# Two normalisations' rows turned by DMA quarters and VectorE blocks instead of TensorE transposes

## The edit

Per batch, x's normalised rows are now written by GpSimd, one batch earlier, stored to DRAM, and loaded back in four quarters of 128 columns, each into 32 partitions. VectorE turns the quarters in 32x32 blocks into an order of rows that the query and gate weights are permuted to match on the host. x2's normalised rows, which were stored already, are loaded and turned the same way, through the same buffer. x gets a third input buffer. TensorE's transposes of both tensors go, except those of x2 for the last two batches; with them goes ScalarE's copy of the transposed x2. The gate moves behind the keys on TensorE.

```diff
+    xn_quarters = xn_rows.rearrange("(b g l) (a c) -> b a l g c", g=GROUPS * TILES, l=DK, a=GROUPS)
+    xn2_quarters = xn2_rows[0:TOKENS, :].rearrange("(b g l) (a c) -> b a l g c", g=GROUPS * TILES, l=DK, a=GROUPS)
...
+        quarters = sb("quarters", [P, TILES * GROUPS, P])
+        x_turned = xn.rearrange("p t (c i) -> p (t c) i", i=SEQ)
+        ordered = quarters.rearrange("p (t g) c -> p t (g c)", t=TILES)
...
+            need(eng, xn_ready, b - 2)
+            need(eng, xbo_ready, (b - 2) * TILES)
             settle(eng)
-            eng.dma_start(xin[:, b % 2, :, :], x_rows[b]).then_inc(x_loaded[b % 2], 16)
...
+                def store_xn(b):
+                    sp.wait_ge(xn_ready, b + 1)
+                    settle(sp)
+                    sp.dma_start(xn_out[b], xn[:, :, :]).then_inc(xn_stored, 16)
+                def load_quarters(source, done):
+                    settle(sp)
+                    for a in range(GROUPS):
+                        sp.dma_start(quarters[a * DK:(a + 1) * DK, :, :], source[a]).then_inc(done, 16)
+                def quarters_x(b):
+                    sp.wait_ge(xn_stored, 16 * (b + 1))
+                    need(sp, x2t_ready, (b - 2) * TILES)
+                    load_quarters(xn_quarters[b], x_quartered)
+                def quarters_x2(b):
+                    sp.wait_ge(xn2_stored, 16 * (b + 1))
+                    sp.wait_ge(xt_full, (b + 3) * TILES)
+                    load_quarters(xn2_quarters[b], x2_quartered)
...
+                for n in range(BATCH):
+                    g = n * DC
+                    if has(n + 1):
+                        store_xn(n + 1)
+                    if has(n - 2):
+                        quarters_x2(n - 2)
+                    move(g, (0, 1))
+                    if has(n + 1):
+                        quarters_x(n + 1)
+                    move(g, (2, 3))
+                    move(g + 2, range(GROUPS))
...
+                def normalise_x(b):
+                    pool.wait_ge(ln1_rstd, b + 1)
+                    need(pool, xt_split, b * TILES)
+                    settle(pool)
+                    for t in range(TILES):
+                        last = nc.gpsimd.tensor_scalar(xn[:, t, :], xin[:, b % 3, t, :], moments[:, 0, t, 0:1],
+                                                       rstd[:, 0, t:t + 1], ALU.subtract, ALU.mult)
+                    last.then_inc(xn_ready, 1)
...
                 def step(n):
                     if n == -2:
                         root(0, 0, ln1_var, ln1_chain, ln1_rstd, xn_ready)
+                        normalise_x(0)
+                    if has(n + 1) and n >= 0:
+                        normalise_x(n + 1)
...
-                def x_hi(b, t):
-                    if t == 0:
+                def x_hi(b, i):
+                    if i == 0:
                         need(act, q_full, b * 2)
-                    act.wait_ge(xt_full, b * TILES + t + 1)
-                    nc.scalar.copy(xt[0][:, :, t * P:(t + 1) * P], bank_a[:, :].rearrange(
-                        "p (c i) -> p c i", c=DC)).then_inc(xt_hi_done, 1)
...
+                    nc.scalar.copy(xt[0][:, 2 * i:2 * i + 2, :], x_turned[:, 2 * i:2 * i + 2, :]).then_inc(
+                        xt_hi_done, 1)
...
-                        if r == 1 and proj and n >= 0:
-                            x_hi(n + 1, 1)
+                        if r >= 2 and proj and n >= 0:
+                            x_hi(n + 1, r - 2)
...
+                def turn_blocks(dst, i, done):
+                    for c in (2 * i, 2 * i + 1):
+                        last = nc.vector.transpose(dst[:, c, :].rearrange("p (g l) -> p g l", l=DK),
+                                                   quarters[:, :, c * DK:(c + 1) * DK])
+                    last.then_inc(done, 1)
+                def turn_x(b):
+                    dve.wait_ge(x_quartered, 16 * GROUPS * (b + 1))
+                    for i in range(2):
+                        turn_blocks(x_turned, i, xt_full)
+                def turn_x2(b):
+                    dve.wait_ge(x2_quartered, 16 * GROUPS * (b + 1))
+                    dve.wait_ge(x2_stored, 16 * (b + 1))
+                    for i in range(2):
+                        turn_blocks(x2t, i, x2t_ready)
...
-                def x_lo(b, t):
-                    dve.wait_ge(xt_hi_done, b * TILES + t + 1)
-                    nc.vector.tensor_tensor(xt[1][:, :, t * P:(t + 1) * P],
-                                            bank_a[:, :].rearrange("p (c i) -> p c i", c=DC),
-                                            xt[0][:, :, t * P:(t + 1) * P].bitcast(F32),
+                def x_lo(b, i):
+                    dve.wait_ge(xt_hi_done, b * 2 + i + 1)
+                    nc.vector.tensor_tensor(xt[1][:, 2 * i:2 * i + 2, :], x_turned[:, 2 * i:2 * i + 2, :],
+                                            xt[0][:, 2 * i:2 * i + 2, :].bitcast(F32),
                                             ALU.subtract).then_inc(xt_split, 1)
...
                     if heads:
                         scores(g)
-                    if proj and n >= 0:
-                        moments_x(n + 1)
+                    if has(n + 2) and n >= -1:
+                        moments_x(n + 2)
                     if heads:
                         invert(g * HPC + 2)
                     if has(n - 3):
                         record(n - 3)
                     if heads:
                         invert(g * HPC + 3)
-                    if proj and n >= 0:
-                        normalise_x(n + 1)
                     if heads:
                         for a in range(GROUPS):
                             turn(g, a)
+                    if late:
+                        turn_x2(n - 2)
+                    if heads:
                         scores(g + 1)
+                    if tail:
+                        attn_lo(g - 2)
+                        attn_lo(g - 1)
+                    if heads:
+                        invert(g * HPC + HPC + 2)
+                        invert(g * HPC + HPC + 3)
+                    if heads:
+                        scores(g + 2)
+                    if proj and n >= 0:
+                        turn_x(n + 1)
                     if late:
                         logits_out(n - 2)
                     if tail:
-                        attn_lo(g - 2)
-                        attn_lo(g - 1)
-                    if heads:
-                        invert(g * HPC + HPC + 2)
+                        x2_out(n - 1, 0)
                     if proj and n >= 0:
-                        x_lo(n + 1, 0)
-                    if heads:
-                        invert(g * HPC + HPC + 3)
-                    if heads:
-                        scores(g + 2)
-                    if proj and n >= 0:
-                        x_lo(n + 1, 1)
-                    if tail:
-                        x2_out(n - 1, 0)
+                        for i in range(2):
+                            x_lo(n + 1, i)
...
-                def x_turn(b, t):
-                    pe.wait_ge(xn_ready, b + 1)
-                    if t:
-                        pe.wait_ge(xt_split, b * TILES + 1)
-                    else:
-                        need(pe, logits_copied, b - 2)
-                        need(pe, xt_split, b * TILES)
-                    transposed(xn, t, xt_full)
...
+                        for m in range(DC):
+                            keys(n + 1, m)
+                    if late:
+                        gate(n - 2)
+                    if heads:
+                        score(g + 2)
                     if late:
                         gate_sum(n - 2)
-                    if proj:
-                        keys(n + 1, 0)
-                        keys(n + 1, 1)
-                        keys(n + 1, 2)
-                        if n >= 0:
-                            x_turn(n + 1, 0)
-                        keys(n + 1, 3)
...
-        "w_attn": rows_to_partitions(np.stack([got[w + n].T for n in "qkvo"]), DC),
+        "w_attn": np.concatenate([rows_to_blocks(got[w + "q"].T)[None],
+                                  rows_to_partitions(np.stack([got[w + n].T for n in "kvo"]), DC)]),
...
-        "w_gate": rows_to_partitions(got["L0_ffn_w_gate"], DC),
-        "c_fc": np.ascontiguousarray(got["L0_ffn_c_fc"].reshape(EXPERTS, GROUPS, DC, P // GROUPS, DFF).swapaxes(
-            2, 3).reshape(EXPERTS, P, DC, DFF)),
+        "w_gate": rows_to_blocks(got["L0_ffn_w_gate"]),
```

More of the change, by code:

```diff
@@ L69, in settle, with attention_block @@
     eng.nop(nofuse=True)
-def attention_block(nc, x, ctx_t, mask, w_attn, b_qk, b_v, b_o, w_gate, out, xn2_rows, table):
+def attention_block(nc, x, ctx_t, mask, w_attn, b_qk, b_v, b_o, w_gate, out, xn_rows, xn2_rows, table):
     from contextlib import ExitStack
@@ L179, in attention_block @@
         defaults_stored = sem("defaults_stored")
-        x_loaded = [sem(f"x_loaded{i}") for i in range(2)]
+        x_loaded = [sem(f"x_loaded{i}") for i in range(3)]
```

(60 more changed lines are left out.)

86 lines of the change are left out of this document (29 added, 57 removed).

## The computation

```
h   = layernorm(x)
q, k, v = h @ wq.T + bq, ctx @ wk.T + bk, ctx @ wv.T + bv
p   = softmax(where(mask, -1e9, q k.T / sqrt(32)))
x   = x + (p v) @ wo.T + bo
h2  = layernorm(x)
w, idx = top_k(softmax(h2 @ w_gate), 2)       # 8192 tokens, 8 experts
x   = x + sum_k w_k * (silu(a) * g) @ c_proj[idx_k]   # a, g = split(h2 @ c_fc[idx_k])
```

## Where the time went without the edit

| what | before |
| --- | --- |
| time, median of 3 runs (lowest, highest) | 2890.12 us (2889.22 to 2893.33) |
| profiled execution, its span | 2889.1 us |
| 500 to 1000 us (about 13 batches): TensorE busy | 496.63 us |
| the same stretch: VectorE, ScalarE, GpSimd busy | 424.02, 374.86, 372.41 us |
| the same stretch: granted clock, DMA share | 1.00, 0.41 |
| the same: VectorE idle until ScalarE's probs, ScalarE's xt_hi | 22.5, 19.1 us |
| the same: VectorE idle until GpSimd's probs, TensorE's scores, GpSimd's rstd | 11.9, 11.0, 2.6 us |

### Its profile

One profiled execution on the slowest core, in us unless ns is written; L12 is line 12 of the kernel. 1 busy time (PEld: TensorE's weight loads), 2 busy tenths in 40 slices (PEclk: granted clock), 3 DMA queues, 4 the chain that ended last, 5 costly groups with the idle time before them and its releaser, 6 DMA issues.

```text
span 2889.1 us, 53422 instructions
## 1 busy us (share of the span) xinstructions
PE 2802.3 (97%) x17712; PEld 2298.7 (80%) x17712; DVE 1560.4 (54%) x5032; ACT 1400.7 (48%) x3688; POOL 1266.0 (44%) x1920
## 2 busy tenths in 40 slices
PE   6999999999999999959999999999999999999997
PEld 5888887888888888737888888888888888888886
DVE  5788888888888888853333242333332422423331
ACT  5777777777777777733233232232332322323221
POOL 5677777777777777651121212122222212221211
PEclk9999999999999999969999999999999999999999
DMA  4353444444334444335343434444443434344312
GB/s 142 103 113 110 114 118 110 113 116 111 100 112 112 112 117 114 92 104 136 86 93 86 85 94 81 99 83 91 91 92 81 103 81 102 77 91 91 71 30 29
DMA packets 214728, 280.59 MB, mean 97 GB/s; under 512 B 38464, under 2 KB 126528, under 8 KB 212928
## 3 DMA queue, kind: packets, MB, share of 16 engines
q1 hardware_dynamic: 151392, 143.84, 19.2%
q0 software_dynamic: 32768, 67.26, 13.5%
q10 hardware_dynamic: 30304, 66.07, 6.9%
HBM read 109.53 MB, written 67.90 MB: 61 GB/s over the span
## 4 chain that ended last, share of the span: by engine, by line
PE 54%; DMA 1%; issue 0%; ACT 0%; POOL 0%; DVE 0%; SPq 0%; POOLq 0%
PE a_ps L1630 18%; PE g_ps L1630 18%; PE y_ps L1645 18%; DMA fc_raw<-in_c_fc 1%; DMA out<-y,recs 1%; DMA xg<-xn_rows,lists 0%; POOL xg L1423 0%; DMA lists<-table 0%; ACT fc_hi L1486 0%; POOL out L1471 0%; ACT L1526 0%; ACT y L1542 0%; DVE hidden L1593 0%; ACT act_part L1526 0%; SPq L1365 0%
## 5 line engine op out<-in xcount | busy, mean ns | idle before, releaser
L1471 POOL DMA_INDIRECT out<-y,recs x128 | 204.2, 1595 | 1189.0 <-ACT y L1542 863.8
L406 POOL TENSOR_SCALAR probs<-probs,row_inv 128x256 f32<-128x256 f32 x1024 | 498.8, 502 | 273.9 <-DVE row_inv L742 268.0
L1593 DVE TENSOR_TENSOR hidden<-act_part,g_ps 128x512 f32<-128x512 f32 x192 | 131.9, 687 | 893.7 <-ACT act_part L1526 893.7
L552 ACT ACTIVATE probs<-probs,low 128x256 f32<-128x256 f32 x1024 | 511.0, 502 | 185.3 <-DVE low L733 166.3
L733 DVE CUSTOM_DVE_ANT_0 probs<-scores_ps,mask_add,row_any 128x256 f32<-128x256 f32 x1024 | 429.2, 474 | 29.3 <-PE scores_ps L1097 26.9
L1630 PE MATMUL a_ps<-xe_hi,fc_hi 128*128 128x512 f32 x768 | 299.9, 390 | 5.6 <-DVE xe_lo L1549 2.9
L1645 PE MATMUL y_ps<-pj_hi,ht_hi 128*128 128x512 f32 x768 | 299.6, 390 | 0.7
L1630 PE MATMUL a_ps<-xe_lo,fc_hi 128*128 128x512 f32 x768 | 299.5, 390 | 0.0
L1630 PE MATMUL a_ps<-xe_hi,fc_lo 128*128 128x512 f32 x768 | 299.3, 390 | 0.0
L1645 PE MATMUL y_ps<-pj_hi,ht_lo 128*128 128x512 f32 x768 | 298.9, 389 | 0.0
L1630 PE MATMUL g_ps<-xe_lo,fc_hi 128*128 128x512 f32 x768 | 298.8, 389 | 0.0
(11 more groups left out here) (204 smaller groups left out, 6524.1 us busy)
## 6 DMA issues: line engine op xcount, KB each, us to landing
probs_m<-blocks SPq DMA_DIRECT2D x1024, 64.0 KB
x_quarters<-xg SPq DMA_DIRECT2D x496, 64.0 KB
fc_raw<-in_c_fc SPq DMA_DIRECT2D x24, 1024.0 KB, 5.8
out<-x_xn ACTq DMA_DIRECT2D x32, 512.0 KB, 2.8
xn_rows<-x_xn ACTq DMA_DIRECT2D x32, 512.0 KB, 4.9
cin<-in_ctx_t ACTq DMA_DIRECT2D x31, 512.0 KB, 5.8
xin<-in_x ACTq DMA_DIRECT2D x31, 512.0 KB, 4.3
pj_raw<-in_c_proj SPq DMA_DIRECT2D x8, 1536.0 KB, 6.6
```

The lines of the kernel that those rows point to most:

```text
L406: last = nc.gpsimd.tensor_scalar(probs[:, r, t, :], probs[:, r, t, :], row_inv[:, r, t:t + 1], 1.0, ALU.mult, ALU.mult)
L552: last = nc.scalar.activation(probs[:, r, t, :], probs[:, r, t, :], ACT.Exp, scale=-1.0, bias=low[:, r, t:t + 1], accum_out=row_sum[:, r, ...
L1471: nc.gpsimd.indirect_dma_start(out=out[:, :], out_offset=bass.IndirectOffsetOnAxis(ap=recs[:, i * CT + t, 0:1].bitcast(U32), axis=0), in_= ...
L1593: nc.vector.tensor_tensor(hidden[:, m % 2, :], act_part[:, m % 2, :], g_ps[m % 2][:, :], ALU.mult).then_inc(gated, 1)
```

## Measured

Slower: a run takes 5.8% more time than it did.

The changed kernel takes 3057.2 us (median of 8 runs, 3049.62 to 3059.4) against 2890.2 us before: 1.0575 times as long, 95% interval 1.0563 to 1.0587. That is 167 us more where 50 were forecast, and outside the range. The profiled execution has a span of 3051.0 us.

The account below looks back on a forecast made before the run. TensorE seemed to bound the attention stage, with VectorE right behind; on VectorE's loop 2.6 - 1.2 + 3.0 - 2.8 = +1.6 us per batch, +50 us over 31 batches, gave 2940 us, range 2865 to 3005 us.

Parts of the forecast that it names:

- That VectorE, not TensorE, would set the outcome: Attention stage: TensorE seems to bound it, but VectorE stands right behind, busy 32.3 of 38.1 us; its loop gains 1.6 us per batch.
- TensorE's saving of 1.8 us a batch: Attention stage: four groups of four transposes leave TensorE; if only TensorE counted, 31 batches would give back 56 us.
- +2.6 us of turns, -1.2 us of normalisation: VectorE, per batch: gains two turns of 1,024 elements per partition, 2.6 us, and loses one normalisation, 1.2 us.
- Waiting for x2's quarters, put at 1.5 us a batch: VectorE: quarters land some 12 us after the second normalisation, wanted after about 11; 1.5 us of waiting.
- Waiting for the second cast of x, put at 1.5 us a batch, against 1.5 us of the old wait given back: VectorE: x's second low half waits behind two ScalarE exponentials, about 1.5 us; the present cast wait, 1.5 us, is given back.
- New waits of 3.0 us, less 2.8 us given back: VectorE, per batch: quarters and second cast add 3.0 us; cast 1.5, scores 0.8 and less loaded ScalarE 0.5 return.
- the sum: VectorE's loop: 2.6 - 1.2 + 3.0 - 2.8 = +1.6 us per batch, +50 us over 31 batches.
- That GpSimd had room for the normalisation: GpSimd: the added normalisation has room, so no time was added for it.
- The strongest way to the other side: VectorE's idle gaps absorb the turns, quarters land in time, TensorE keeps the pace: about 2840 us; chance of faster 0.28.

## Review

### Why the prediction failed

**What made the kernel slower.** The largest part that runs show is the order of work: two reorderings that leave every operation in place gave back 82 of the 167 us together (2975.3 us).

The first is around x's new route. VectorE takes both low parts of x between the masks of the third and of the fourth head group, ahead of a reciprocal that GpSimd's scaling and the block turns need, and the second low part waits for a ScalarE cast that stands behind two further exponentials. The fourth group's masks come late, the last exponentials and the queries' copy behind them too, and TensorE stands for 2.5 us a batch and then mostly runs for about 4 us at or near half clock. With x by the new route and x2 as before the kernel took 2994.2 us (104 us more than before). The same kernel with only VectorE's order altered, the reciprocal and the routing ahead of and between the low parts, took 2920.9 us. In the full change the same order gave back 16 us alone and 26 once the second wait was out of the way.

The second is the gate's new place: its sum on TensorE waits for a ScalarE copy that stands behind the second group's exponentials and the keys' copies. One slot later it gave back 55 of the 167 us (3001.7 us).

Of the 85 us that stay with both reorderings, about 30 come with x's route (2920.9 us with x alone, 2891.4 before) and 54 with x2's route and the gate's place (2975.3 against 2920.9 us). In that trace VectorE's turns of x2, 1.38 us a batch, stand ahead of the second group's masks; TensorE waits 1.3 us a batch for those masks and 1.1 us for ScalarE's copies of the keys, and the kernel with x alone has neither wait. That x2's turns make these waits is likely but not shown, as no run leaves them out.

**That VectorE, not TensorE, would set the outcome.** The prediction took TensorE's saving of 1.8 us a batch as lost because VectorE stood right behind TensorE. The direction held, and much of the time went through that part of the batch. But VectorE's load explains little: it is busy for 33.4 us of a batch of 43.4 after the change, 32.4 of 38.2 before. With x alone by the new route, taking nearly all its turns off VectorE changed nothing (2992.9 against 2994.2 us). The term "+2.6 us of turns, -1.2 us of normalisation" had about the right size (2.8 us of turns measured, 1.0 us more of busy time in all), and the wrong role for x: its four turns lay under a wait for ScalarE. That the direction came out right is in part luck.

**Waiting for x2's quarters, put at 1.5 us a batch.** It was zero in the trace. The store landed in 3.4 us and the loads in time; the step was too pessimistic.

**Waiting for the second cast of x, put at 1.5 us a batch, against 1.5 us of the old wait given back.** Right in size as a pair: VectorE's wait for the casts was 1.5 us a batch before and 1.6 after. Its new place was under-priced: with x alone by the new route, the order that removes it gave back 73 us, or 2.4 us a batch, and TensorE's clock rose from 0.95 to 1.00 in the stretch with it.

**New waits of 3.0 us, less 2.8 us given back.** This is the step that failed. The prediction had VectorE's waits grow by 0.2 us a batch; they grew by 4.4 (5.1 to 9.5), which with 1.0 us of busy time is the 5.3 us a batch that the kernel lost. The wait for ScalarE's exponentials, of which 0.5 us was to come back, grew from 1.7 to 4.4 us. Part of it is TensorE's stall at the gate: ScalarE's copies of transposed probabilities came late from it, and with the gate's sum later the wait fell from 51.1 to 28.4 us in the stretch. The wait for GpSimd's scaled probabilities grew from 0.9 to 2.1 us and that for GpSimd's normalised x was new, 0.8 us. Only 0.6 us of the wait for scores came back.

**What the sum left out.** It had no term for the gate's new place (55 us), though the diff moved ScalarE's copy behind the keys' copies and left TensorE's sum ahead of the output projection. It had none for TensorE's clock, which was 1.00 before and 0.94 after, because it kept TensorE's own waits at zero.

**That GpSimd had room for the normalisation.** It takes 4.1 us a batch there, against 1.2 us on VectorE. The Trainium skill, GPSIMD Engine Reference, Engine selection, calls operations with one tensor input roughly line-rate on GpSimd; this one, with two operands per partition, took 2074 ns against VectorE's 629. The measurement decides here. Still the room was there: with it back on VectorE the kernel took 3077.5 us, 20 us more. It shows more once the order is repaired: with x alone by the new route VectorE then waits 1.8 us a batch for it. How much of the 30 us that then remain it makes was not tried.

**The strongest way to the other side** was that VectorE's gaps would absorb the turns. For x's turns they did. x2's route costs only 8 us more than TensorE's when the gate's wait is out of the way but x's low parts still hold VectorE (3001.7 against 2994.2 us), and 54 us when they don't (2975.3 against 2920.9 us): one wait hid the other's cost. The change didn't make the kernel faster, as the wait at ScalarE's cast now stood ahead of a reciprocal and the wait at the gate's copy was new.

Left open: what within x's and x2's routes makes the 30 and 54 us that remain with both reorderings, whether the altered order would also speed up the kernel before (it was not run there; its trace has that reciprocal in time, with 0.19 us of waiting for its exponentials), and what the half clock costs by itself. Filling TensorE's wait with unused matmuls only moved the low clock behind another wait (3077.2 us).

### What to carry to other kernels

When work moves to engines with idle time, look in each engine's program order for what stands between the moved operation's input and the next operation that another engine needs: a wait for a partner in the middle of an in-order stream delays everything behind it, and the operations' own time may cost nothing, as x's turns did here. An operation that is needed soon by a third engine (here a reciprocal) goes ahead of one that waits. Two such waits in one loop can hide each other, so judge repairs, and the parts of a change, together: 55 and 16 us alone were 82 us together, and x2's part cost 8 us beside one wait and 54 without it.

### What the runs showed of the hardware

Of twelve idle gaps of TensorE of 2.5 us, one in a batch of 43 us, ten were followed by about 4 us at 0.50 to 0.62 of the full clock and two by 1.00, though TensorE was busy 89% of the stretch; with x alone by the new route all twelve gaps of 2.2 to 2.6 us were followed by 0.50 to 0.67. In the kernel before, with gaps of 0.2 us (0.5 at most), the clock stayed at 1.00, and with gaps up to 1.4 us (x's route alone with the altered order) the stretch showed 1.00 too. Yet in the full change with both reorderings two gaps of 1.1 to 1.8 and 0.9 to 1.1 us, with 2.2 us between the matmuls that end them, were followed by 3.9 us at 0.50 to 0.63 in six of twelve batches, and by 1.00 in the other six. GpSimd subtracted and multiplied by two per-partition operands at 2074 ns for 128x512 floats, while it scaled 128x256 by one per-partition operand and a constant in 491 ns. The added transfers, 76,000 packets more (290,889 against 214,728), cost almost no visible wait in the changed kernel (0.9 us in 500), where the DMA share of the stretch rose from 0.41 to 0.51.
